# A vision tower on one core: the loops of patch embedding and experts written out

**Trace summary.** How to read it: one execution, slowest core, us unless ns; L and a number is a source line. 1 busy time by engine, 2 the same in 40 slices (tenths; PEclk the granted TensorE clock), 3 DMA queues, 4 the chain that set the end, 5 groups by cost and what they waited for, 6 DMA issues and landing times. The chain is left out here.

```text
span 2005.6 us, 41743 instructions
## 1 busy us (share of the span) xinstructions
PE 1836.5 (92%) x12324; PEld 1276.9 (64%) x12324; DVE 1412.6 (70%) x4191; ACT 749.2 (37%) x1800; POOL 1014.8 (51%) x709
## 2 busy tenths in 40 slices
PE   5778879999999999999999999999729999999997
PEld 2344446666666666666666666666518888888886
DVE  6888825777777777687786787777736767665654
ACT  4666623333333323323333333333214434444443
POOL 0000037677776777777777777677522222344343
PEclk8776679999999999999999999999959999999999
DMA  8999740000000100000000001000046555576662
GB/s 345 384 364 362 290 131 17 27 30 27 27 29 27 35 21 30 32 27 27 29 26 27 29 26 32 24 29 25 19 129 206 180 197 168 184 250 218 205 220 72
DMA packets 135263, 226.91 MB, mean 113 GB/s; under 512 B 35454, under 2 KB 103815, under 8 KB 135022
## 3 DMA queue, kind: packets, MB, share of 16 engines
q1 hardware_dynamic: 118862, 203.90, 29.8%
q0 software_dynamic: 14928, 20.88, 3.1%
q10 hardware_dynamic: 1360, 1.00, 0.2%
HBM read 180.53 MB, written 37.28 MB: 109 GB/s over the span
## 5 line engine op out<-in xcount | busy, mean ns | idle before, releaser
L955 POOL TENSOR_TENSOR att_swapped<-att_swapped,att_sin_t 128x784 f32<-128x784 f32 x192 | 355.6, 1852 | 416.5 <-ACT att_swapped L865 415.7
L963 POOL TENSOR_TENSOR att_rot<-att_rot,att_swapped 128x784 f32<-128x784 f32 x192 | 355.7, 1853 | 96.4 <-DVE att_rot L1041 91.0
L668 PE MATMUL pj<-att_x,att_wqk 128*128 128x392 f32 x768 | 298.8, 512 | 10.0 <-DMA att_sin_t<-in_c_sin 10.0
L865 ACT ACTIVATE att_swapped<-pj 128x784 f32<-128x784 f32 x192 | 158.0, 823 | 373.3 <-PE pj L676 295.6
L1722 POOL DMA_INDIRECT out<-ffn_y,ffn_token x112 | 115.0, 1027 | 280.3 <-DVE ffn_y L1468 255.1
L738 PEld LDWEIGHTS s_bank<-att_rot 64*128 64x128 f32 (+1 forms) x3072 | 211.4, 162 | 60.2 <-issue 11.2
L1051 DVE TENSOR_TENSOR att_sm<-s_bank,att_mask 128x528 f32<-128x528 f32 x192 | 135.7, 707 | 155.8 <-PE s_bank L738 113.1
L1693 ACT ACTIVATE ffn_hid<-ffn_h,ffn_b 128x256 f32<-128x256 f32 x336 | 134.9, 474 | 281.2 <-PE ffn_h L1605 279.8
L1618 PE MATMUL ffn_o<-ffn_w,ffn_hid 128*128 128x192 f32 x1344 | 229.2, 327 | 0.0
L1618 PEld LDWEIGHTS ffn_o<-ffn_w,ffn_hid 128*128 128x128 f32 x1344 | 217.0, 190 | 0.6 <-issue 0.3
L738 PE MATMUL s_bank<-att_rot 64*128 64x196 f32 (+1 forms) x3072 | 211.1, 276 | 5.5 <-POOL att_rot L963 5.5
(11 more groups left out here) (167 smaller groups left out, 2751.9 us busy)
## 6 DMA issues: line engine op xcount, KB each, us to landing
tok_patches<-in_patches SPq DMA_DIRECT2D x98, 768.0 KB, 6.3
ffn_w<-in_w SPq DMA_DIRECT2D x112, 576.0 KB
att_x<-xT SPq DMA_DIRECT2D x32, 392.0 KB, 2.8
ffn_rows<-dispatched SPq DMA_DIRECT2D x56, 196.0 KB, 2.8
h_rows<-tok_hs SPq DMA_DIRECT2D x98, 96.5 KB, 5.6
att_hres<-h_rows SPq DMA_DIRECT2D x32, 193.0 KB
ffn_b<-in_b SPq DMA_DIRECT2D x56, 96.0 KB
ffn_fix_rows<-dispatched SPq DMA_DIRECT2D x24, 196.0 KB
```

Source lines behind the costliest of these rows:

```text
L668: ins = pe.matmul(out(side), lhs(side, slice(0, 128), 1 - side, side), rhs(side, slice(0, 128), 1 - side, side), start=first, stop=not first)
L865: act.activation(swapped[:, n % 2].rearrange("p t i n -> p t (i n)"), pj[QK_SLOT[n]][:, ::-1, 0:2 * N], ACT.Copy).then_inc(qk_swapped, 1)
L955: pool.tensor_tensor(swapped[:, n % 2], swapped[:, n % 2], sin_t[:, n % 2].unsqueeze(2).broadcast_to([128, 2, 2, N]), ALU.mult).then_inc(q ...
L963: pool.tensor_tensor(dst, dst, swapped[:, n % 2], ALU.add).then_inc(qk_rotated, 1)
```

**Starting point.**

- time, median of 3: 2011.93 us (2010.38 to 2013.2)
- profiled execution: 2007.67 us, span 2005.6 us, granted clock 0.946
- patch embedding: from about 15 us to about 255 us of the span
- experts: from about 1480 us to the end
- busy: PE, PEld, DVE, ACT, POOL: 1836.5, 1276.9, 1412.6, 749.2, 1014.8 us
- instruction fetches (q14 and q8): 89 and 24 packets, 0.73 and 0.39 MB

**Computes.**

```python
# patch embedding: per-patch weights, channels merged per patch
decoded = jnp.einsum('bcnp,nfp->bcnf', x_patched, decode_weights) + decode_biases[None, None, :, :]
h = jnp.einsum('bcnf,nc->bnf', decoded, merge_weights) + merge_biases[None, :, None]
h = h + attn(_layernorm(h))
# experts: one route per token, the most probable `capacity` tokens of each expert are kept
probs = jax.nn.softmax(xf @ switch_w + switch_b, axis=-1)
prob_max, routes = jnp.max(probs, axis=-1), jnp.argmax(probs, axis=-1)
...
h1 = jax.nn.gelu(jnp.einsum('ecd,edf->ecf', buf[:E], w1) + b1[:, None, :], approximate=False)
o = jnp.einsum('ecf,efd->ecd', h1, w2) + b2[:, None, :]
y = jnp.where(keep[:, None], o[routes, dest_c], xf)
h = h + (y * prob_max[:, None])
```

**Patch.** In `tokenize` and `experts` every `Fori` becomes a Python `for`, so that each round stands in the program of its engine with constants in the place of registers: waits, slices and plain DMA addresses. Work, order and buffers stay. The loop of the attention stage is not touched. `chain.enter` and `chain.leave`, which told the helper the register's part of its count, go with the loops.

```diff
-            with sp.Fori(3, ROUNDS) as r:
+            for r in range(3, ROUNDS):
                 for s in range(RING):
                     refill(r, s)
                     store_rooted(*before(r - 1, s, 2))
...
-            with act.Fori(2, ROUNDS) as r:
+            for r in range(2, ROUNDS):
                 for s in range(RING):
                     step(r, s)
...
-            with dve.Fori(1, ROUNDS) as r:
-                chain.enter(r - 1, RING)
+            for r in range(1, ROUNDS):
                 for s in range(RING):
                     step(r, s)
-            chain.leave(ROUNDS - 1)
...
-            with pe.Fori(2, ROUNDS) as r:
+            for r in range(2, ROUNDS):
                 for s in range(RING):
                     step(r, s)
...
-            with sp.Fori(1, EARLY) as i:
+            for i in range(1, EARLY):
                 for s in range(S):
                     free_slot(i, s)
                     load(i * S + s, s)
...
-            with sp.Fori(EARLY + 1, ROUNDS_OF_GROUPS) as i:
+            for i in range(EARLY + 1, ROUNDS_OF_GROUPS):
...
-            with dve.Fori(1, PROUNDS) as i:
-                chain.enter(i - 1, 6 * TRIES)
+            for i in range(1, PROUNDS):
                 for s in range(S):
                     early_group(i, s, 0)
-            chain.leave(PROUNDS - 1)
             settle_ties()
-            with dve.Fori(PROUNDS, EARLY) as i:
-                chain.enter(i - PROUNDS, 6 * TRIES)
+            for i in range(PROUNDS, EARLY):
...
-            with dve.Fori(EARLY + 1, LAST) as i:
-                chain.enter(i - EARLY - 1, 6 * S + 4 * FIXES)
+            for i in range(EARLY + 1, LAST):
...
-            with pe.Fori(EARLY, LAST) as i:
+            for i in range(EARLY, LAST):
                 for s in range(S):
                     late_group(i, s)
...
-            with act.Fori(1, NG // S - 1) as i:
+            for i in range(1, NG // S - 1):
...
-            with pool.Fori(0, EARLY) as i:
+            for i in range(0, EARLY):
...
-            with pool.Fori(EARLY, ROUNDS_OF_GROUPS) as i:
+            for i in range(EARLY, ROUNDS_OF_GROUPS):
```

More of the change, by code:

```diff
@@ L1557, in _ @@
                 early_group(0, s, 0)
-            with dve.Fori(1, PROUNDS) as i:
-                chain.enter(i - 1, 6 * TRIES)
+            for i in range(1, PROUNDS):
                 for s in range(S):
                     early_group(i, s, 0)
-            chain.leave(PROUNDS - 1)
             settle_ties()
-            with dve.Fori(PROUNDS, EARLY) as i:
-                chain.enter(i - PROUNDS, 6 * TRIES)
+            for i in range(PROUNDS, EARLY):
                 for s in range(S):
                     early_group(i, s, 1)
-            chain.leave(EARLY - PROUNDS)
             for s in range(S):
                 late_group(EARLY, s)
-            with dve.Fori(EARLY + 1, LAST) as i:
-                chain.enter(i - EARLY - 1, 6 * S + 4 * FIXES)
+            for i in range(EARLY + 1, LAST):
                 for s in range(S):
                     late_group(i, s)
-            chain.leave(LAST - EARLY - 1)
             for s in range(S):
@@ L1656, in _ @@
                 early_group(0, s, 0)
-            with pe.Fori(1, PROUNDS) as i:
+            for i in range(1, PROUNDS):
                 for s in range(S):
@@ L1661, in _ @@
             count_hits(PSTEPS)
-            with pe.Fori(PROUNDS, EARLY) as i:
+            for i in range(PROUNDS, EARLY):
                 for s in range(S):
                     early_group(i, s, 1)
-            with pe.Fori(EARLY, LAST) as i:
+            for i in range(EARLY, LAST):
                 for s in range(S):
```

**Outcome.** The edit saved 1.8% of the run time.

The changed kernel takes 1974.22 us, the median of 4 runs (1973.83 to 1977.65), against 2011.16 us for the kernel before on the same chip: a ratio of 0.982 (0.980 to 0.984), 37 us less. The profiled execution spans 1972.3 us where it spanned 2005.6 us.

A forecast was written before the change was run, and what follows sets the result against it. The prediction took TensorE to pace the experts and VectorE's mixing to hold up TensorE in patch embedding. It booked nothing for experts or attention and 8 us of at most 11 us for patch embedding, giving 2004 us, range 1990 to 2018.

The forecast's parts named there:

- the change leaves the long attention stage alone: Attention stage: the change touches only two other stages, so no gain or loss was booked here.
- the term: Patch embedding, VectorE's mixing: registers cost 0.12 us a step, 11 us at most over 91 steps, 8 us kept.
- TensorE at a low granted clock: Patch embedding: TensorE, clock 0.72, busy 39.93 us of 50, would partly limit a shorter step; about three quarters kept.
- nothing booked: Expert stage: register arithmetic and jump back are hidden behind TensorE's matmuls, 8.58 against 8.57 us; no gain for 56 groups.
- The feared cost: Patch embedding: fetching written-out code through full DMA engines adds 0.2 us to each of 91 steps, 2030 us; slower 0.18.

**Why the prediction was wrong.**

The prediction was 2004 us, within 1990 to 2018; 1974.22 us was measured. The direction held, and partly for the reason given, as patch embedding did become shorter. The size was off by more than four times (8 us forecast, 37 us measured), and about half of the gain came from where none had been looked for.

**The main cause: a loop that was not changed moved in the program.** The prediction opened with the statement that the change leaves the long attention stage alone. That step failed. Attention, from its first projection to its last routing matmul, went from 1209.0 to 1190.5 us. In the kernel before, VectorE sat idle for some 3.2 us at the head of its attention loop after the jump back (37.9 us in 12 spells), while the loop's code was fetched again, 5 packets of 8 KB a pass; TensorE lost 16.8 us waiting for the rotations, VectorE's operations ahead of its projections, that came late from it. Writing out VectorE's patch loop, which lies ahead, moved the beginning of the attention loop from instruction 450 to 1157, and the refetching ended: 2 packets in place of 67.

Runs showed that it is the position. With 40 empty instructions ahead of the attention loop and no loop written out, the kernel before took 1992.32 us, 19.3 us less than the 2011.58 us measured beside it. With 61 of them in the changed kernel, which puts the loop back to its old place within 128 instructions (one further on, by the trace), the spells returned and it took 1994.48 us, 20 us more. With 128 in the kernel before, which leaves that place as it was, it took 2010.79 us, no different, so that it isn't the empty instructions themselves. The rival, that the stage before left the chip in a better state, can't explain the first two: patch embedding took 232.1 and 217.4 us in them, as in the kernels they were made from (231.7 and 217.6 us).

The trace of the kernel before shows why the position counts. The code comes in packets of 8192 bytes, and two instructions of the loop's body ran before the next packet had to come, the edges after that lying 128 instructions apart. So the 269 instructions of the body began 2 instructions ahead of a block's edge and lay in four blocks. Shifted by 40, or by the written-out loop, they lie in three, and those were not fetched again.

The Trainium skill states on its page "Runtime: NRT & Kernel Launch", under "Instruction fetch mechanics", that code is fetched ahead in sequence and that a taken branch to a target outside the blocks held forces a fetch before execution goes on. The trace agrees: the idle time lies behind the jump back, 3.27 us in the pass shown, and fetch packets come 1.03 and 3.44 us after the jump. The same section gives blocks of 16 KiB, that is 256 instructions. For VectorE the packets of this case are 8 KB, their edges lie 128 instructions apart, and a shift of 128 left the stall in place, so here the measurement decides: blocks of 128.

The trace of the kernel before had shown the stall: the wait row of VectorE that names "issue" (37.9 us, 12 times, longest 3.4) and the count of instruction packets in a stage whose code is a loop. The prediction didn't use them; it looked only at the stages that the diff names.

**Patch embedding: the mechanism was right, the term was too small.** The prediction booked 0.12 us a step for registers on VectorE's path, 11 us at most over 91 steps, and kept 8 us on the ground that TensorE at a low granted clock would take part of it back. The stage became 14.1 us shorter, 2.39 to 2.24 us a step. The mixing, the four operations in which VectorE blends the channels, gained 0.11 us, nearly as booked. The rest is 0.04 us a step, on average, in the gap between the layernorm and the next mixing, of which the prediction had nothing and whose cause no run tells. And TensorE took nothing back: with its granted clock at 0.74 between 110 and 160 us the changed kernel made its steps at VectorE's pace, VectorE waiting for others less than 1 us in all between 30 and 220 us. That VectorE is the engine that counts was shown apart: with its patch loop alone written out, the stage fell to 218.7 us, and with all of the change but that loop it took 230.9 us (the kernels took 1977.27 us against 2011.58 us, and 2009.15 us against 2012.53 us).

**Experts: nothing booked, nothing found.** The time from group to group was 8.58 us in the loop and 8.57 us in the groups that were already written out, and stayed 8.57 to 8.58 us. From the end of attention to the end of the span it is 532.5 us before and 532.3 us after. A piece of the loop that already stands written out is a good control for such a change.

**The feared cost did not come.** The prediction's way to a slower kernel was that code fetched through full DMA engines would hold the engines up, 2030 us. In the changed kernel 21 instruction packets were fetched between 30 and 220 us, with the DMA engines full, and the steps were shorter than before. What was slow was not fetching code that runs once, but fetching a loop's code again after the jump back.

What remains open: how many blocks VectorE holds (a body in three was not fetched again, one in four was), and whether the stall begins where the blocks say. By this count a body of 269 instructions lies in four blocks only if it begins at one of the last 12 places of a block; tried were 1 and 2 instructions ahead of the edge, which stalled, and some 62 and 90, which did not.

**What to carry to other kernels.**

Before forecasting an edit to a program with hardware loops, look at the loops that it doesn't touch: an idle row that names "issue" at the first operation of a loop's body, together with instruction packets that recur with each pass, was here a stall that edits ahead of it on the same engine removed and brought back. A few empty instructions ahead of the loop tell whether it is the position, and can repair it: here 40 of them gave 19.3 us, half of what the whole change gave. And when a change of many loops is timed, time one engine's loop alone: one of fifteen carried nearly all of it, and more than half of that was not its own.

**What was not expected of the hardware.**

The position of a loop of 269 instructions on VectorE, at a distance of 40 instructions, was worth 1% of a kernel of 2 ms. One jump back that missed cost VectorE 3.2 us idle, and TensorE, which was fed by it through buffers, 1.4 us a time. With the stall gone, the queue that had brought 67 packets in 970 us brought 2 to 4.

In patch embedding the DMA share already stood at 1.00 with 366 GB/s between 110 and 160 us, and yet 388 GB/s were moved in the same window of the changed kernel, whose steps were shorter (409 between 60 and 110 us, 371 before): a share of 1.00 was not a limit.
